# Recurrence with a decayed state: k normalised in channels by rows, as q is, instead of by transposes back

## The chip, the cores and the metric

One core of one Trainium2 chip. The metric is the device time of one execution in microseconds (us). The kernel before takes 2628.47 us, the median of 3 runs (2628.45 to 2629.53).

## The reference, cut to what matters

`x` is [4, 1024, 512], float32 throughout. Of one layer, the attention part is a linear recurrence with 16 heads of 128 channels:

```python
xn = layernorm(x)
q = silu(causal_dwconv(xn @ Wq, qconv_w, qconv_b))      # 4 taps along the tokens
k = silu(causal_dwconv(xn @ Wk, kconv_w, kconv_b))
v, beta, gate = xn @ Wv, sigmoid(xn @ Wb + bb), silu(xn @ Wg)
q = layernorm(q.reshape(B, L, H, 128)) * qn_w + qn_b    # over the 128 channels of a head
k = layernorm(k.reshape(B, L, H, 128)) * kn_w + kn_b
S = (1 - b_t) * S + b_t * outer(v_t, k_t); o_t = S @ q_t      # for each token t and head
s = (o * gate) @ Wo
g = silu(ffn of the half of the tokens with the highest scores, 0 for the others)
out = x + s * g
```

## The kernel before, in words

The kernel has four stages one after the other: the token stage (to about 130 us), the recurrence (to about 1850 us), the feed-forward part on the kept tokens, and the gated output projection. Only the recurrence, `stage_recurrence`, is touched.

It has 64 heads (4 sequences of 16), and a step for each. All five engines run the same list of steps, and each step works on four heads at once: A is the head of the step, B, C and D the heads 1, 2 and 3 steps older. A head's 1024 tokens are 8 chunks of 128 (`NC` = 8). "Channels" means that a tile has channels in its partitions and tokens along its rows; "tokens" means the other way. Each engine works in the order written in its `step`, and semaphores (`after_step`) tie the engines. In sequence 0, heads 0 to 15, the weights are split into a high and a low part on ScalarE and GpSimd (`w_hi`, `w_lo`, `wv_hi`, `wv_lo`) and stored in DRAM; the later sequences load the parts. At the start of each new sequence xn (`xt_hi`, `xt_lo`) is loaded again.

- **TensorE** in a step: projection of q for A in two halves (L1208 to L1210), transposes of q for B (`QT`), first half of the projection of k, transposes of C's tok_k back to channels (`KB`, semaphore k_back), second half, transposes of k for B to tokens (`KT`), updates of D (`UP`, L1269), scores of D (`SC`, L1281), projection of v for A (L1230 to L1232), the transpose of the rows 1/sigma and shift of q (L1293), outputs of D (`OUT`, L1303 and L1305). The six intermediate results share the two halves of `ps_work` in turn (`pos % 2`), and each waits until the result two before it is read.
- **VectorE**: convolution of k for A (L1005, three instructions), D's decayed state k_state (L1111; in the code it belongs to C and is done at the end of C's step), the ranking of tokens (L1128, or L1138 to L1146), v_beta (L1061), a scan that makes the decay matrix (L1072), q's scaling by rows (L1049, L1052), q's statistics (L1016), convolution of q (L1005), k's statistics from `tok_k` (L1016), six small instructions (L1028 to L1036), the states of D (L1089, L1093), scores times decays (L1098), shifts (L1042).
- **ScalarE**: silu of q and k (L929), bias and last tap (L895), `q_cm` and `k_cm` (L885; k_cm reads what KB left in PSUM), `tok_k` out of PSUM (L903), the copy of the rows to SBUF (L909) and their store and broadcast load (L912, L919), the normalisation of tok_k (L965), the copy of the outputs (L972) and their store, and the loads of decays and cumulated decays. All these DMAs are issued on ScalarE's queue.
- **GpSimd**: `tok_k` times kn_w (L786, waits for the second scaling of q), `q_cum` (L801), in sequence 0 `wv_lo` (L794) and `w_lo` (L809), plus kn_b (L813), the power that gives 1/sigma (L819), a scatter of token ids every second step (L834).

So q is normalised in channels: 1/sigma and shift of each token are transposed to rows, stored in DRAM and loaded back broadcast to all partitions, and VectorE multiplies and adds. k is normalised in tokens (ScalarE, a scale and bias for each token), and transposed back.

Of the kernel before, what the change touches and what calls it, by code (L numbers as in the profile page):

```python
# [7 lines left out]
ALU = mybir.AluOpType  # L8
# [4 lines left out]
P = 128  # L13
# [57 lines left out]
def stage_tokens(nc, s, a, scratch, keep):  # L71
# [3 lines left out]
    with ExitStack() as ctx:  # L75
# [6 lines left out]
        def sem(name):  # L82
# [26 lines left out]
            stats_done mean_done var_done rstd_done shift_done xn_done score_done t_done hi_done lo_done gate_mm  # L109
# [161 lines left out]
        def _(dve):  # L271
            def statistics(n, par):

                after(dve, S["mean_done"], n)
# [5 lines left out]
                dve.wait_ge(S["stats_done"], n + 1)  # L280
                for c in range(NC):
                    last = nc.vector.bn_aggr(mean_var[par][:, c], stats[:, c])
                last.then_inc(S["mean_done"], 1)
                dve.wait_ge(S["mean_done"], n + 1)
# [230 lines left out]
def stage_recurrence(nc, s, a, scratch, keep, kept):  # L515
# [7 lines left out]
    with ExitStack() as ctx:  # L523
# [6 lines left out]
        def sem(name):  # L530
# [9 lines left out]
        q_silu = two("q_silu", [P, L])  # L540
        q_rows = sb("q_rows", [P, 2, L])
# [10 lines left out]
        o_sb = two("o_sb", [P, NC, P])  # L552
# [4 lines left out]
        q_row_parts = sb("q_row_parts", [2 * NC, P])  # L557
# [19 lines left out]
            q_rows_turned q_rows_copied q_rows_stored q_rows_loaded k_back k_weighted k_tokens_done q_ready k_ready k_state_done v_beta_done  # L577
            dmat_done scores_mm scores_done updates_mm states_done outputs_mm outputs_done q_cum_done
            score_loaded greater_done ties_done slot_done id_done scattered"""
# [10 lines left out]
        decay_loaded = [sem(f"decay_loaded{i}") for i in range(2)]  # L590
        cum_loaded = [sem(f"cum_loaded{i}") for i in range(2)]
# [8 lines left out]
        QT, KB, KT, UP, SC, OUT = range(6)  # L600
# [165 lines left out]
        def _(pool):  # L766
# [11 lines left out]
            def step(u, par, split):  # L778
# [17 lines left out]
                if D_.live:  # L796

                    after_step(pool, "q_ready", D_.i)
                    after_pair(pool, cum_loaded[D_.par], D_.pair)
                    after_step(pool, "outputs_mm", D_.i - 1)  # L800
                    nc.gpsimd.tensor_tensor(q_cum[:], q_cm[D_.par][:], cum_all[D_.par][:], ALU.mult  # L801
                                            ).then_inc(S["q_cum_done"], 1)
# [13 lines left out]
                if B_.live:  # L816
                    after_step(pool, "small_done", B_.i, 6)
                    after_step(pool, "q_rows_turned", B_.i - 1)
# [41 lines left out]
        def _(act):  # L860
            act.wait_ge(keep["norm_loaded"], 16 * 6)

            def load_decay(par, i, pair):

                after_step(act, "dmat_done", i - 2)
                act.dma_start(decay_all[par][:], row(scratch["decay"], i).partition_broadcast(P)
                              ).then_inc(decay_loaded[par], 16)

            def load_cum(par, i, pair):
                after_step(act, "states_done", i - 2, NC - 1)  # L870
                after_step(act, "q_cum_done", i - 2)
                act.dma_start(cum_all[par][:], row(scratch["cum"], i).partition_broadcast(P)
                              ).then_inc(cum_loaded[par], 16)

            def step(u, par, odd, split):
                A_, B_, C_, D_, nxt = (At(u, par, lag, odd) for lag in (0, LAG_B, LAG_C, LAG_D, -1))
                proj_of = lambda pos: ps_proj[:, (par + pos) % 2]

                def ready(j, name_in, per, source, name_out, out):

                    after_step(act, name_in, C_.i, per)
                    after_step(act, "scores_mm", C_.i - 2)
                    if j == 0:
                        after_step(act, "q_cum_done", C_.i - 2)
                    nc.scalar.activation(out[:], source, ACT.Identity,  # L885
                                         bias=norm[:, j, 1:2], scale=norm[:, j, 0:1]).then_inc(S[name_out], 1)

                def tap(j):
# [5 lines left out]
                    after_step(act, ("q_silu", "k_turned")[j], A_.i - 1)  # L894
# [4 lines left out]
                def tokens():  # L899
                    after_step(act, "k_turned", B_.i)  # L900
                    after_step(act, "k_back", B_.i - 1)
                    after_step(act, "k_weighted", B_.i - 1)
                    nc.scalar.activation(tok_k[:], work(KT), ACT.Copy).then_inc(S["k_tok"], 1)  # L903

                def store_rows():

                    after_step(act, "q_rows_turned", B_.i)
                    after_step(act, "q_rows_stored", B_.i - 1, 16)
                    nc.scalar.activation(q_row_parts[:], work(SC)[0:2 * NC, 0:P], ACT.Copy  # L909
                                         ).then_inc(S["q_rows_copied"], 1)  # L910
                    after_step(act, "q_rows_copied", B_.i)
                    act.dma_start(row(scratch["q_rows"], B_.i).rearrange("(m p) -> m p", p=P), q_row_parts[:]  # L912
                                  ).then_inc(S["q_rows_stored"], 16)

                def load_rows():

                    after_step(act, "q_rows_stored", B_.i, 16)
                    after_step(act, "q_scaled", B_.i - 1, 2)
                    act.dma_start(q_rows[:].rearrange("p k t -> p (k t)"),  # L919
                                  row(scratch["q_rows"], B_.i).partition_broadcast(P)  # L920
                                  ).then_inc(S["q_rows_loaded"], 16)

                def silu(j):
                    n = "qk"[j]
                    after_step(act, n + "_conv", B_.i, PAD)
                    if j == 0:
                        after_step(act, "q_turned", B_.i - 2)
                        after_step(act, "q_ready", B_.i - 2)
# [933 lines left out]
```

## Time and profile before

| | |
|---|---|
| median of 3 runs | 2628.47 us |
| profiled execution | 2628.81 us |
| its span | 2627.0 us |
| mean granted clock of TensorE | 0.982 |
| TensorE busy | 2504.8 us (95%) |
| VectorE busy | 1813.8 us (69%) |
| ScalarE busy | 1083.8 us (41%) |
| GpSimd busy | 848.1 us (32%) |

The shares are means over the whole span, and the four stages differ. Busy times leave out waiting; a wait that an instruction meets after it has started counts as its own duration. In a row of the timeline, instructions of one kind that follow each other are merged (x8): the duration is from the first start to the last end.

### The profile page before, as it was taken

The page shows a single profiled execution, that of the slowest core. Times are in us where ns is not written, and L with a number is a line of the kernel's source. Part 1 is how long each engine was busy: PE and PEld are TensorE (multiplying, and loading weights), DVE is VectorE, ACT ScalarE, POOL GpSimd, SP SyncE. Part 2 cuts the span into 40 slices and gives each one's busy share as a digit, 9 for nine tenths or more (in the row PEclk, how much of TensorE's full clock was granted, in tenths as well). Part 3 has the DMA queues.
Part 4 walks back from the last instruction along what each step waited for, and adds up shares of the span by engine and source line. Part 5 has one row for each costly group of instructions (what it writes and reads, how often), then busy time and mean ns, then how long its engine had stood idle before and what let it go on. Part 6 is the DMA issues. An engine that isn't in the chain of part 4 may idle for free. (4 is left out here: it accounts for less than half of the span.)

```text
span 2627.0 us, 43782 instructions
## 1 busy us (share of the span) xinstructions
PE 2504.8 (95%) x15296; PEld 2215.4 (84%) x15296; DVE 1813.8 (69%) x3332; ACT 1083.8 (41%) x1513; POOL 848.1 (32%) x442
## 2 busy tenths in 40 slices
PE   4889999999999999999999999997899998999997
PEld 4778888889999989999989999996788887888886
DVE  5589999988988888889888989887421222433232
ACT  5454455444545444444444444443433323322221
POOL 1245545434343434343434343444100000211220
PEclk8989999999999999999999999998999999999998
DMA  7555555654445464444465444543561101431320
GB/s 272 171 177 170 192 186 176 211 192 161 160 153 168 160 224 160 165 163 152 160 215 179 155 162 158 171 154 105 164 224 49 64 32 64 135 138 49 112 87 25
DMA packets 232134, 395.10 MB, mean 150 GB/s; under 512 B 58358, under 2 KB 159990, under 8 KB 219130
## 3 DMA queue, kind: packets, MB, share of 16 engines
q1 hardware_dynamic: 125946, 192.21, 22.4%
q10 hardware_dynamic: 97408, 176.71, 19.9%
q0 software_dynamic: 8704, 25.19, 3.1%
q8 instruction: 45, 0.74, 0.1%
q14 instruction: 31, 0.25, 0.0%
HBM read 304.88 MB, written 97.55 MB: 153 GB/s over the span
## 5 line engine op out<-in xcount | busy, mean ns | idle before, releaser
L1005 DVE SCALAR_TENSOR_TENSOR xn_rows<-ps_proj,conv,xn_rows 128x1021 f32<-128x1021 f32 x381 | 486.6, 1277 | 11.6 <-ACT xn_rows L895 2.5
L1208 PE MATMUL ps_proj<-xt_hi,w_hi 128*128 128x512 f32 x1008 | 413.0, 410 | 14.5 <-DVE xn_rows L1005 8.1
L1210 PE MATMUL ps_proj<-xt_hi,w_lo 128*128 128x512 f32 x1008 | 397.9, 395 | 0.0
L1209 PE MATMUL ps_proj<-xt_lo,w_hi 128*128 128x512 f32 x1008 | 396.6, 393 | 0.0
L786 POOL TENSOR_TENSOR rc_k_state<-rc_tok_k,k_norm_rows 128x1024 f32<-128x1024 f32 x64 | 153.7, 2402 | 587.4 <-DVE rc_q_silu L1052 502.6
L1230 PE MATMUL ps_proj<-wv_hi,xt_hi 128*128 128x256 f32 x1024 | 294.9, 288 | 0.6 <-PEq L75 0.6
L1231 PE MATMUL ps_proj<-wv_lo,xt_hi 128*128 128x256 f32 x1024 | 289.5, 283 | 0.0
L1232 PE MATMUL ps_proj<-wv_hi,xt_lo 128*128 128x256 f32 x1024 | 289.4, 283 | 0.0
L1208 PEld LDWEIGHTS ps_proj<-xt_hi,w_hi 128*128 128x128 f32 x1008 | 191.1, 190 | 53.5 <-issue 11.7
L819 POOL TENSOR_TENSOR rc_rstd_shift<-rc_small,rc_minus_half 128x16 f32<-128x16 f32 x64 | 187.2, 2924 | 124.8 <-DVE rc_small L1036 124.8
L1210 PEld LDWEIGHTS ps_proj<-xt_hi,w_lo 128*128 128x128 f32 x1008 | 190.3, 189 | 42.7
L1209 PEld LDWEIGHTS ps_proj<-xt_lo,w_hi 128*128 128x128 f32 x1008 | 191.1, 190 | 35.8
L965 ACT ACTIVATE rc_tok_k<-rc_tok_k,rc_rstd_shift 128x128 f32<-128x128 f32 x512 | 204.2, 481 | 38.5 <-ACT rc_q_row_parts L909 38.5
L1642 DVE TENSOR_TENSOR ff_wide_lo<-ff_wide,ff_wide_hi 128x512 fp32r<-128x512 f32 x64 | 44.3, 692 | 247.7 <-ACT ff_wide_hi L1557 247.5
L909 ACT ACTIVATE rc_q_row_parts<-rc_ps_work 16x128 f32<-16x128 f32 x64 | 17.1, 267 | 467.2 <-PE rc_ps_work L1293 467.2
L1230 PEld LDWEIGHTS ps_proj<-wv_hi,xt_hi 128*128 128x128 f32 x1024 | 196.1, 192 | 1.0 <-issue 1.0
L1231 PEld LDWEIGHTS ps_proj<-wv_lo,xt_hi 128*128 128x128 f32 x1024 | 196.3, 192 | 0.0
L1232 PEld LDWEIGHTS ps_proj<-wv_hi,xt_lo 128*128 128x128 f32 x1024 | 196.0, 191 | 0.0
L1303 PE MATMUL rc_ps_work<-rc_v_beta,rc_scores 128*128 128x128 f32 x1024 | 191.6, 280 | 3.5 <-DVE rc_scores L1098 3.5
L1638 DVE TENSOR_TENSOR gt_wide<-gt_ps_turn,gt_gate 128x512 f32<-128x512 f32 x64 | 44.2, 691 | 194.4 <-ACT gt_gate L1550 194.4
L895 ACT ACTIVATE xn_rows<-ps_proj,conv 128x1024 f32<-128x1024 f32 x127 | 152.8, 1203 | 60.6 <-PE ps_proj L1210 60.3
L1305 PE MATMUL rc_ps_work<-rc_states,rc_q_cum 128*128 128x128 f32 x896 | 175.9, 279 | 0.0
(181 smaller groups left out, 5766.8 us busy)
## 6 DMA issues: line engine op xcount, KB each, us to landing
rc_q_rows<-scratch_q_rows ACTq DMA_DIRECT2D x64, 1024.0 KB, 4.9
rc_decay_all<-scratch_decay ACTq DMA_DIRECT2D x64, 512.0 KB, 3.7
rc_cum_all<-scratch_cum ACTq DMA_DIRECT2D x64, 512.0 KB, 3.9
scratch_o<-rc_o_sb ACTq DMA_DIRECT2D x64, 512.0 KB, 4.4
w_hi<-scratch_w_split SPq DMA_DIRECT2D x48, 512.0 KB, 4.1
w_lo<-scratch_w_split SPq DMA_DIRECT2D x48, 512.0 KB, 5.2
wv_hi<-scratch_wv_split SPq DMA_DIRECT2D x24, 512.0 KB, 3.9
wv_lo<-scratch_wv_split SPq DMA_DIRECT2D x24, 512.0 KB, 4.8
```

The costliest lines, as they stand in the source:

```text
L786: nc.gpsimd.tensor_tensor(k_tokens[:], tok_k[:], k_norm_rows[:, 0:1].to_broadcast([P, NC, P]), ALU.mult).then_inc(S["k_weighted"], 1)
L819: nc.gpsimd.tensor_tensor(rstd_shift[:, :, 0], small[:, 5], minus_half[:], ALU.pow).then_inc(S["rstd_done"], 1)
L965: last = nc.scalar.activation(tok_k[:, c], tok_k[:, c], ACT.Identity, bias=rstd_shift[:, 1, 1, c:c + 1], scale=rstd_shift[:, 1, 0, c:c + 1])
L1005: nc.vector.scalar_tensor_tensor(out=act_cm[j][:, back:], in0=projected[:, 0:L - back], scalar=conv[par][:, j, t:t + 1], in1=act_cm[j][:, ...
L1208: nc.tensor.matmul(out, hi, xt_hi[:, k, cols], start=k == 0, stop=False)
L1209: nc.tensor.matmul(out, hi, xt_lo[:, k, cols], start=False, stop=False)
L1210: last = nc.tensor.matmul(out, lo, xt_hi[:, k, cols], start=False, stop=k == KC - 1)
L1230: nc.tensor.matmul(out, xt_hi[:, k, cols], wv_hi[:, k], start=k == 0, stop=False)
L1231: nc.tensor.matmul(out, xt_hi[:, k, cols], wv_lo[:, k], start=False, stop=False)
L1232: last = nc.tensor.matmul(out, xt_lo[:, k, cols], wv_hi[:, k], start=False, stop=k == KC - 1)
L1303: last = nc.tensor.matmul(out, scores[:, c], values, start=True, stop=c == 0)
L1305: last = nc.tensor.matmul(out, q_cum[:, c * P:(c + 1) * P], states[:, c - 1], start=False, stop=True)
```

## The change

k is normalised in channels too. Its silu goes to a buffer `k_silu` of its own, the transpose L1293 turns rows of q and of k (32 columns instead of 16), they are stored together and loaded apart, and VectorE scales k as it does q, behind the convolution of k. ScalarE makes `k_cm` from it a step later (`ready_k`). The transposes KB are gone, with ScalarE's reading of them. tok_k is still made and normalised in tokens, for the updates. With five results left, the halves of `ps_work` alternate from step to step (`(par + pos) % 2`). `k_cm`, `decay_all`, `cum_all` and `o_sb` have one buffer instead of two. `decayed_state` for ScalarE is defined and not called; VectorE's instruction for it stays. In the token stage one semaphore takes the place of two.

```diff
-        k_cm = two("k_cm", [P, L])
+        q_silu, k_silu = two("q_silu", [P, L]), two("k_silu", [P, L])
+        q_rows, k_rows = sb("q_rows", [P, 2, L]), sb("k_rows", [P, 2, L])
+        k_cm = sb("k_cm", [P, L])
-        decay_all = two("decay_all", [P, L])
-        cum_all = two("cum_all", [P, L])
-        o_sb = two("o_sb", [P, NC, P])
+        decay_all = sb("decay_all", [P, L])
+        cum_all = sb("cum_all", [P, L])
+        o_sb = sb("o_sb", [P, NC, P])
-        QT, KB, KT, UP, SC, OUT = range(6)
+        QT, KT, UP, SC, OUT = range(5)
...
             def load_decay(par, i, pair):
-                after_step(act, "dmat_done", i - 2)
+                after_step(act, "dmat_done", i - 1)
...
             def load_cum(par, i, pair):
-                after_step(act, "states_done", i - 2, NC - 1)
-                after_step(act, "q_cum_done", i - 2)
+                after_step(act, "states_done", i - 1, NC - 1)
+                after_step(act, "q_cum_done", i - 1)
...
+                def ready_k():
+                    after_step(act, "k_scaled", D_.i, 2)
+                    after_step(act, "scores_mm", D_.i - 1)
+                    nc.scalar.activation(k_cm[:], k_silu[D_.par][:], ACT.Identity,
+                                         bias=norm[:, 1, 1:2], scale=norm[:, 1, 0:1]).then_inc(S["k_ready"], 1)
...
+                def load_rows(j, X):
+                    after_step(act, "rows_stored", X.i, 16)
+                    after_step(act, "qk"[j] + "_scaled", X.i - 1, 2)
+                    parts = row(scratch["rows"], X.i)[2 * L * j:2 * L * (j + 1)]
+                    act.dma_start((q_rows, k_rows)[j][:].rearrange("p k t -> p (k t)"), parts.partition_broadcast(P)
+                                  ).then_inc(S["qk"[j] + "_rows_loaded"], 16)
+                def decayed_state():
+                    after_step(act, "k_tokens_done", C_.i)
+                    after_step(act, "dmat_done", C_.i)
+                    for c in range(NC):
+                        last = nc.scalar.activation(k_state[C_.par][:, c], k_state[C_.par][:, c], ACT.Copy,
+                                                    scale=dmat[C_.par][:, c, P - 1:P])
+                    last.then_inc(S["k_state_done"], 1)
...
                 if B_.live:
                     silu(0)
+                if D_.live:
+                    ready_k()
+                if B_.live:
                     silu(1)
...
                 if C_.live:
-                    ready(0, "q_scaled", 2, q_silu[C_.par][:], "q_ready", q_cm[C_.par])
+                    ready_q()
+                    load_rows(1, C_)
...
-                if C_.live:
-                    ready(1, "k_back", 1, work(KB), "k_ready", k_cm[C_.par])
-                    load_cum(C_.par, C_.i, C_.pair)
                 if B_.live:
                     tokens()
                 if A_.live:
                     tap(1)
+                if C_.live:
+                    load_cum(C_.par, C_.i, C_.pair)
...
+            def scale(j, C_):
+                n = "qk"[j]
+                values, rows = (q_silu, k_silu)[j][C_.par], (q_rows, k_rows)[j]
+                after_step(dve, n + "_rows_loaded", C_.i, 16)
+                after_step(dve, n + "_turned", C_.i)
+                nc.vector.tensor_tensor(values[:], values[:], rows[:, 0], ALU.mult).then_inc(S[n + "_scaled"], 1)
+                after_step(dve, n + "_scaled", C_.i, 2, 1)
+                nc.vector.tensor_tensor(values[:], values[:], rows[:, 1], ALU.add).then_inc(S[n + "_scaled"], 1)
...
                 if A_.live:
                     convolve(1, A_, par)
                 if C_.live:
+                    scale(1, C_)
                     after_step(dve, "k_tokens_done", C_.i)
...
-                if C_.live:
-                    after_step(pe, "k_normed", C_.i)
-                    if first_done(D_.i):
-                        after_step(pe, "k_ready", 0)
-                    after_step(pe, "outputs_done", D_.i - 1)
-                    turn(work(KB), lambda c: tok_k[:, c]).then_inc(S["k_back"], 1)
...
                     after_step(pe, "k_silu", B_.i)
-                    after_step(pe, "stats_done", B_.i, 2, 1)
-                    turn(work(KT), lambda c: act_cm[1][:, c * P:(c + 1) * P]).then_inc(S["k_turned"], 1)
+                        after_step(pe, "outputs_done", D_.i - 1)
+                    turn(work(par, KT), lambda c: k_silu[B_.par][:, c * P:(c + 1) * P]).then_inc(S["k_turned"], 1)
...
                     after_step(pe, "k_state_done", D_.i)
-                    if C_.live:
-                        after_step(pe, "k_ready", C_.i)
+                    if B_.live:
+                        after_step(pe, "stats_done", B_.i, 2, 1)
```

## Rows read from the trace of the kernel before

**Rows 1.** The page, busy time: engine, us (share of the span), instructions
```profile
PE 2504.8 (95%) x15296; PEld 2215.4 (84%) x15296; DVE 1813.8 (69%) x3332; ACT 1083.8 (41%) x1513; POOL 848.1 (32%) x442
```
**Rows 2.** Windows: from:to, us, busy by engine, granted clock, DMA share, GB/s
```profile
186.40:522.70 336.30, 321.68 (x2174) 291.33 (x2173) 310.31 (x541) 161.39 (x221) 166.32 (x71) 0.99 0.57 187
...
1002.00:1369.20 367.20, 367.20 (x2536) 336.44 (x2534) 326.29 (x631) 170.16 (x238) 147.57 (x63) 1.00 0.50 167
```
**Rows 3.** Timeline of TensorE: start, us, engine, line, instruction, count
```profile
1581.60 0.27 PE L1293 MATMUL rc_ps_work<-ident,rc_rstd_shift 128*16 128x128 f32 x1
...
1590.57 1.03 PE L1184 MATMUL rc_ps_work<-ident,rc_q_silu 128*128 128x128 f32 x8
...
1594.21 1.03 PE L1184 MATMUL rc_ps_work<-ident,rc_tok_k 128*128 128x128 f32 x8
1595.00 0.48 PE L1208 MATMUL ps_proj<-xt_hi,w_hi 128*128 128x512 f32 x1
1595.33 0.40 PE L1209 MATMUL ps_proj<-xt_lo,w_hi 128*128 128x512 f32 x1
...
1597.86 1.03 PE L1184 MATMUL rc_ps_work<-ident,xn_rows 128*128 128x128 f32 x8
...
1602.00 0.36 PE L1230 MATMUL ps_proj<-wv_hi,xt_hi 128*128 128x256 f32 x1
...
1607.83 0.27 PE L1293 MATMUL rc_ps_work<-ident,rc_rstd_shift 128*16 128x128 f32 x1
```
**Rows 4.** Groups of VectorE, 1002.0 to 1369.2: count, busy, mean ns, idle before
```profile
L1016 DVE BATCH_NORM_STATS2 rc_stats<-rc_tok_k 128x6 f32<-128x128 f32 x112 | 23.1, 278 | 24.2 <-ACT rc_tok_k L903 24.2
L1052 DVE TENSOR_TENSOR rc_q_silu<-rc_q_silu,rc_q_rows 128x1024 f32<-128x1024 f32 x14 | 17.2, 1225 | 0.5
...
L1049 DVE TENSOR_TENSOR rc_q_silu<-rc_q_silu,rc_q_rows 128x1024 f32<-128x1024 f32 x14 | 17.0, 1213 | 7.0 <-DMA rc_q_rows<-scratch_q_rows 5.8 <-PE rc_ps_work L1184 1.2
```
**Rows 5.** Timeline of VectorE in two neighbouring steps, with idle time before
```profile
1573.76 1.65 DVE L1016 BATCH_NORM_STATS2 rc_stats<-rc_tok_k 128x6 f32<-128x128 f32 x8 [2.74 <-ACT rc_tok_k L903]
...
1591.47 1.23 DVE L1049 TENSOR_TENSOR rc_q_silu<-rc_q_silu,rc_q_rows 128x1024 f32<-128x1024 f32 x1 [1.03 <-DMA rc_q_rows<-scratch_q_rows]
1592.73 1.23 DVE L1052 TENSOR_TENSOR rc_q_silu<-rc_q_silu,rc_q_rows 128x1024 f32<-128x1024 f32 x1
1593.87 1.67 DVE L1016 BATCH_NORM_STATS2 rc_stats<-rc_ps_work 128x6 f32<-128x128 f32 x8
...
1599.99 1.65 DVE L1016 BATCH_NORM_STATS2 rc_stats<-rc_tok_k 128x6 f32<-128x128 f32 x8 [0.63 <-ACT rc_tok_k L903]
1601.67 0.19 DVE L1028 TENSOR_TENSOR rc_small<-rc_stats 128x16 f32<-128x16 f32 x1
```
**Rows 6.** Timeline of GpSimd around the same step
```profile
1576.32 2.91 POOL L819 TENSOR_TENSOR rc_rstd_shift<-rc_small,rc_minus_half 128x16 f32<-128x16 f32 x1 [3.54 <-DVE rc_small L1036]
...
1598.84 2.36 POOL L813 TENSOR_TENSOR rc_k_state<-rc_k_state,k_norm_rows 128x1024 f32<-128x1024 f32 x1
```
**Rows 7.** Timeline of ScalarE in the same step
```profile
1598.93 1.02 ACT L903 ACTIVATE rc_tok_k<-rc_ps_work 128x1024 f32<-128x1024 f32 x1 [2.44 <-PE rc_ps_work L1184]
```
**Rows 8.** Timeline of VectorE and GpSimd in the split stage
```profile
376.46 2.44 DVE L1029 TENSOR_TENSOR rc_small<-rc_stats 128x16 f32<-128x16 f32 x1
...
376.45 2.41 POOL L813 TENSOR_TENSOR rc_k_state<-rc_k_state,k_norm_rows 128x1024 f32<-128x1024 f32 x1
```
**Rows 9.** Waits in 186 to 523 us: us in total, times, longest
```profile
DVE rc_q_silu L1049 <- DMA rc_q_rows<-scratch_q_rows: 9.3, 6, 2.4
...
PE rc_ps_work L1293 <- DVE rc_rstd_shift L1042: 13.0, 9, 2.2
```
**Rows 10.** DMA issues: count, KB each, median us from issue to landing
```profile
rc_q_rows<-scratch_q_rows ACTq DMA_DIRECT2D x64, 1024.0 KB, 4.9
...
scratch_q_rows<-rc_q_row_parts ACTq DMA_DIRECT2D x64, 8.0 KB, 1.9
```
**Rows 11.** Waits of TensorE in 600 to 1600 us
```profile
PE ps_proj L1208 <- DMA xt_lo<-scratch_xt_lo: 4.4, 2, 2.2
```
**Rows 12.** Waits of TensorE in 1814 to 1850 us, the recurrence's tail
```profile
PE rc_ps_work L1269 <- ACT rc_k_cm L885: 4.3, 1, 4.3
```

More of the change, by code:

```diff
@@ L272, in statistics @@
             def statistics(n, par):
-                after(dve, S["mean_done"], n)
+                after(dve, S["stats_done"], 2 * n)
                 for c in range(NC):
@@ L798, in step @@
                     after_step(pool, "q_ready", D_.i)
[L799 removed]
+                    after_step(pool, "cum_loaded", D_.i, 16)
                     after_step(pool, "outputs_mm", D_.i - 1)
[L801 removed]
+                    nc.gpsimd.tensor_tensor(q_cum[:], q_cm[D_.par][:], cum_all[:], ALU.mult
                                             ).then_inc(S["q_cum_done"], 1)
@@ L876, in step, with ready_q @@
                 A_, B_, C_, D_, nxt = (At(u, par, lag, odd) for lag in (0, LAG_B, LAG_C, LAG_D, -1))
+                past = At(u, par, LAG_D + 1, odd)
                 proj_of = lambda pos: ps_proj[:, (par + pos) % 2]
-                def ready(j, name_in, per, source, name_out, out):
-                    after_step(act, name_in, C_.i, per)
+                def ready_q():
+                    after_step(act, "q_scaled", C_.i, 2)
                     after_step(act, "scores_mm", C_.i - 2)
[L883 to L886, printed above, removed]
+                    after_step(act, "q_cum_done", C_.i - 2)
+                    nc.scalar.activation(q_cm[C_.par][:], q_silu[C_.par][:], ACT.Identity,
+                                         bias=norm[:, 0, 1:2], scale=norm[:, 0, 0:1]).then_inc(S["q_ready"], 1)
@@ L909, in store_rows @@
[L909 to L921, printed above, removed]
+                    after_step(act, "rows_turned", B_.i)
@@ L967, in step, with work, first_kept_rows @@
                     last.then_inc(S["k_normed"], 1)
-                    load_rows()
+                    load_rows(0, B_)
+                if isinstance(D_.i, int) and D_.i == N - 1:
+                    first_kept_rows()
                 if D_.live:
                     after_step(act, "outputs_mm", D_.i)
-                    after_pair(act, o_stored[D_.par], D_.pair - 1)
-                    nc.scalar.activation(o_sb[D_.par][:], work(OUT), ACT.Copy).then_inc(S["outputs_done"], 1)
+                    after_pair(act, o_stored[past.par], past.pair)
+                    nc.scalar.activation(o_sb[:], work(par, OUT), ACT.Copy).then_inc(S["outputs_done"], 1)
                     after_step(act, "outputs_done", D_.i)
-                    act.dma_start(o_rows[:, :, bass.ds(D_.i * P, P)], o_sb[D_.par][:]).then_inc(o_stored[D_.par], 16)
-            def work(pos):
-                return ps_work[:, pos % 2]
-            def first_kept_rows(i):
-                if i == N + 1:
-                    act.wait_ge(S["k_turned"], N)
-                    kept.normalise(act, 0)
-            steps(act, step, first_kept_rows)
+                    act.dma_start(o_rows[:, :, bass.ds(D_.i * P, P)], o_sb[:]).then_inc(o_stored[D_.par], 16)
+            def work(par, pos):
+                return ps_work[:, (par + pos) % 2]
+            def first_kept_rows():
+                act.wait_ge(S["q_silu"], N)
+                act.wait_ge(S["k_silu"], N)
+                kept.normalise(act, 0)
+            steps(act, step)
         @block.vector
         def _(dve):
-            def work(pos):
-                return ps_work[:, pos % 2]
+            def work(par, pos):
+                return ps_work[:, (par + pos) % 2]
             def chunks(ap):
@@ L1086, in first_half @@
                     after_step(dve, "outputs_mm", D_.i - 1)
-                    after_pair(dve, cum_loaded[D_.par], D_.pair)
-                    updates = chunks(work(UP))
+                    after_step(dve, "cum_loaded", D_.i, 16)
+                    updates = chunks(work(par, UP))
                     nc.vector.tensor_copy(states[:, 0], updates[:, 0]).then_inc(S["states_done"], 1)
@@ L1178, in _, with work @@
         def _(pe):
-            def work(pos):
-                return ps_work[:, pos % 2]
+            def work(par, pos):
+                return ps_work[:, (par + pos) % 2]
             def turn(out, source):
@@ L1782, in build @@
         "ids": dram("ids", [s.B * s.L, 1], I32),
-        "q_rows": dram("q_rows", [s.N, 2 * s.L]),
+        "rows": dram("rows", [s.N, 4 * s.L]),
         "kept_x": dram("kept_x", [s.B * s.SEL, s.D]),
```

92 lines of the change are left out of this document (43 added, 49 removed).

## The prediction

> **What bounds the kernel now.** I read the page first, then the stages by windows, then one step on each engine. The page shows TensorE busy for 95% of the span [rows 1]; that is a mean over unlike stages, and only the recurrence (heads 0 to 63, from about 130 to 1850 us) is touched. The windows part it in two [rows 2]. From 1002.0 to 1369.2 us lie 14 steps of 26.23 us each, and TensorE is busy for all 367.20 us of them at a granted clock of 1.00: pure TensorE, with VectorE busy for 326.29. From 186.4 to 522.7 us lie 12 steps of 28.0 us, in which weights are still split into parts; TensorE leaves 14.6 us idle there, VectorE 26.0, and most of TensorE's idle time is a wait for VectorE's shift, 13.0 us in 9 waits [rows 9].
>
> The trace gives one period as the distance between the transposes L1293: 1581.60 to 1607.83 is 26.23 [rows 3]. In a plain step VectorE has only two kinds of gap: before the first scaling of q (the q_rows DMA) and before k's statistics (tok_k from ScalarE). In the 14 steps they come to 7.0 and 24.2 us [rows 4]; in a pair of neighbouring steps near 1590 us they are 2.74, 1.03 and 0.63 [rows 5]. So two steps of VectorE without those waits take 2x26.23 - 4.40 = 48.06 us, 24.03 a step (the 14 steps give 26.23 - 31.2/14 = 24.00). VectorE's whole reserve is 2.2 us a step. That is the number on which all hangs.
>
> **What the change removes.** Eight transposes of tok_k a step. Their block starts at 1594.21 and the next matmul at 1595.00; that matmul is followed by the next after 0.33 us where 0.23 is usual [rows 3]. So 0.79 + 0.10 = 0.89 us of TensorE a step go, and its period would be 25.34. ScalarE's copy k_cm stays, read from SBUF instead of PSUM, and ScalarE is busy for only 170.16 of 367.20 us [rows 2]: nothing. The transposed block of rows grows from 16 to 32 columns and stays one matmul of 128: nothing, as its 0.27 us [rows 3] would have to grow tenfold to matter.
>
> **What it adds.** On VectorE `scale(1)`: two TENSOR_TENSOR of 128x1024 f32 over two SBUF operands, the form of L1049 and L1052 (1213 and 1225 ns [rows 4]). Start to start they take 2.40 us, from 1591.47 to 1593.87 [rows 5], of which some 0.03 is the late start after a wait; I take 2.38. Nothing leaves VectorE: `decayed_state` is defined for ScalarE but no step calls it, so the k_state product L1111 stays. VectorE's period becomes 24.03 + 2.38 = 26.41, above the 25.34 of TensorE and above the 26.23 of today.
>
> Then VectorE has no wait left before k's statistics, and the next thing shows: GpSimd. It starts three products when L1052 ends (1593.96) and ends them at 1598.84 + 2.36 = 1601.20 [rows 5, 6]; VectorE without its 0.63 us wait would reach the small product L1028 at 1601.04. The split stage shows what an overlap does: L1029, as small as L1028 (0.19 us [rows 5]), takes 2.44 us and ends at 378.90 with GpSimd's L813, which ends at 378.86 [rows 8]. So L1028 is held for 1601.20 - 1601.04 = 0.16 us; rounding in the trace makes it 0.1 to 0.2, I take 0.1. The Trainium skill ("SBUF — State Buffer", Who interferes with whom) says that GpSimd and such a VectorE instruction hold one shared port pair in turn, each for a whole instruction; the trace agrees, by the 2.44 us just named.
>
> A plain step then takes 26.51, +0.28; 47 steps lie behind the split stage: **+13 us** (bounds +0.18 and +0.34 a step: +8 to +16).
>
> **Why nothing else is later.** Time 0 is the end of the convolution of k. VectorE, in its order and by these lengths: scaling k ends at 2.4, the decayed state at 3.5, the ranking at 4.7 or 5.7, v_beta at 5.9 or 6.9, the scan at 8.1 or 9.0, q's scaling at 10.4 or 11.4, q's statistics at 12.0 or 13.0, its convolution at 15.8 or 16.8, and k's statistics follow. TensorE, half a projection being 2.86 us and eight transposes 0.79 [rows 3]: q's projection ends at 5.7, its transposes at 6.5 (q_silu is there by about 4.5), k's projection at 12.3 or, held by v_beta, 12.7, k's transposes at 13.7 at the latest; tok_k is copied 1.02 us long after that [rows 7], by 14.9, and VectorE arrives at 15.8 or later. Updates need q's statistics read (13.0), scores need tok_k: both on time. V's projection, 5.8 us with what follows up to L1293 [rows 3], waits up to 0.4 us for q's convolution and ends about when the shift does, at 22.2. `ready_k` on ScalarE now stands between silu(0) and silu(1) and waits for k_scaled: 2.4, when silu(0) ends; silu(1) slips by 1.3 us, with k's transposes not before 12.3. `load_cum` waits for this step's states (20.9) with store_rows behind it on ScalarE's queue, which isn't wanted before 22.3; o_sb and the next silu stand behind that. `load_decay` waits for the scan (9.0) and is reached at 12. Single buffers thus cost nothing. The k_rows load is issued about 12 and wanted at 26: the 4.9 us to landing of its twin [rows 10] fit in. The q_rows load is wanted 2.4 us later than now, so its waits (1.03 in rows 5) go; if traffic makes it 1.5 us later still, they are back.
>
> **Split stage.** Each of 13 intervals gets 2.38 on a chain that is VectorE and GpSimd already: +30.9. In return the q_rows waits of the stage, 9.3 us in 6 waits [rows 9], none above 2.4, are covered. **+21.5 us.** TensorE's 0.89 is worth nothing there, since it waits. Bounds: +15 if a further 1 us of each pair hides, +31 if the q_rows load slips by as much.
>
> **Borders and tail.** At each new sequence TensorE waits for xt (4.4 us in 2 waits between 600 and 1600 us [rows 11]), and all behind it is late. VectorE reaches k's statistics over 1.2 us after tok_k, and can take so much of such a stall: -1.3 three times, **-4**. In the tail updates of head 62 waited 4.3 us for k_cm, because k_cm empties the PSUM half that they write [rows 12]; this wait falls with k_back, and followed through, outputs of 62 end about 7 us earlier; scaling k of head 61 costs 2.4, and the k_rows load of head 63, now exposed, is in that count: **-5** (0 to -8).
>
> **Sum.** The profiled execution took 2628.81 us beside a span of 2627.0, within 0.02% of the median 2628.47. 2628.8 + 13 + 21.5 - 4 - 5 = 2654.3.
>
> **Rivals.**
> (a) Faster: TensorE stays the bound because VectorE takes in k's scaling. For: TensorE is 95% busy, and VectorE is idle for 41 us of 367 [rows 2]. Against: its reserve in plain steps is 2.2 us, and from TensorE's shorter step only 25.34 - 24.03 = 1.31 us would be left; it decides only if both products together cost less than 1.31 us, where the rows say 2.38. Price: 47 x -0.89 = -42, split stage 0, tail -7: about 2580. Chance 0.07.
> (b) No change: the terms cancel (plain steps at +0.1, the split stage hiding half, tail and borders at their best): 2628.8 + 5 + 12 - 6 - 8 = 2632. Chance 0.07.
> (c) Much slower: k's products meet a GpSimd instruction. GpSimd is idle from the end of the power L819 (1579.23 [rows 6]), before k's convolution, until the scatter or q_scaled, so for it something must put GpSimd late, such as q_cum's wait for the single cum buffer. If each step lost one instruction of 2.4 us [rows 6]: +61 x 2.4, about 2800. By the skill's rule on the shared pair the loser stands still for the whole instruction, which is this price. Chance 0.02.
> (d) Late rows: 64 MB more through DMA queues whose share is 0.50 [rows 2], and a rows store of double size (8 KB so far, 1.9 us to landing [rows 10]). If every second step waits 1 us again: 30 x 0.8, 2654 + 24 = 2678. Chance 0.10.
> (e) The change isn't what it says, and the decayed state does leave VectorE: 26.41 less about 1.2 for a product of this form is 25.2, as much as TensorE; then about 2590. The diff speaks against it: 0.01.
>
> **Numbers.** The forecast (VectorE-bound, 2638 to 2672) holds 0.73, (a) to (e) the rest. Range: low end from the low bounds, 2628.8 + 8 + 15 - 6 - 8 = 2638, widened to 2634 toward (b); high end 2678 from (d). A difference under 0.2% (5.3 us) can't be told from none: slower is the forecast, (c) and (d), 0.85; same 0.07; faster (a), (e), 0.08.
>
> **What would show it.** Right: the period of plain steps in 26.4 to 26.6 with VectorE hardly idle; TensorE idle about 1.1 us a step, waiting for k's convolution, q's convolution or v_beta; no wait of k's statistics for tok_k; L1028 held a little in every step; split steps 1.6 to 2.4 us longer; GpSimd ending before k's products start. Wrong: plain steps of 25.3 (a); a new wait for k_rows, cum or the q_rows DMA (d); products of k lasting over 2 us (c). The step that I trust least is that two waits of VectorE vanish fully and nothing but 0.1 us takes their place.

## The result and the profile after

The changed kernel takes 2655.33 us, the median of 4 runs (2652.62 to 2659.00), beside 2628.46 of the kernel before (4 runs): a ratio of 1.0103, 95% interval 1.0086 to 1.0121. It is slower by 1.0%, as forecast; the predicted time was 2654. The profiled execution of the changed kernel is the slowest of the four: 2659.0 us, with a span of 2657.1 beside 2627.0 before. The accounts below are made on the two spans, 30.1 us apart; the medians are 26.9 apart, so about 3 us of the accounts belong to this one execution.

The page of the changed kernel, busy time by engine, answers to [rows 1]:

```profile
span 2657.1 us, 43238 instructions
PE 2489.1 (94%) x14784; PEld 2183.2 (82%) x14784; DVE 1974.9 (74%) x3460; ACT 1087.4 (41%) x1513; POOL 849.7 (32%) x442
```

TensorE has lost 512 matmuls, VectorE has gained 128 instructions and 161 us of busy time. The windows of the changed kernel (from:to, us, busy time of TensorE, weight load, VectorE, ScalarE, GpSimd, granted clock, DMA share, GB/s), first the split stage, then 12 plain steps, answer to [rows 2]:

```profile
186.20:543.10 356.90, 323.30 (x2077) 292.74 (x2078) 346.55 (x566) 162.74 (x221) 166.23 (x71) 0.96 0.62 210
1053.00:1368.70 315.70, 311.77 (x2077) 280.22 (x2077) 307.32 (x565) 146.38 (x204) 126.07 (x54) 1.00 0.60 200
```

The 12 split steps took 336.3 us before and take 356.9. In all of them TensorE now waits for VectorE's shift (us in total, times, longest, 186 to 543 us), where it was 13.0 us in 9 waits before [rows 9]:

```profile
PE rc_ps_work L1309 <- DVE rc_rstd_shift L1069: 32.6, 12, 4.7
```

So the lower granted clock of this stage, 0.96 beside 0.99, is not what makes it longer: TensorE has time left, and VectorE is busy for 346.55 of the 356.90 us and waits for nothing outside it but q's rows (2.0 us). A step with both of GpSimd's split products shows the chain as [rows 8] do, now with two small products of VectorE held one after the other:

```profile
387.82 2.44 DVE L1056 TENSOR_TENSOR rc_small<-rc_stats 128x16 f32<-128x16 f32 x1
390.18 2.42 DVE L1057 TENSOR_TENSOR rc_small<-rc_stats 128x16 f32<-128x16 f32 x1
...
387.82 2.39 POOL L807 TENSOR_TENSOR w_lo<-raw,w_hi 128x1024 fp32r<-128x1024 f32 x1
390.17 2.39 POOL L811 TENSOR_TENSOR rc_k_state<-rc_k_state,k_norm_rows 128x1024 f32<-128x1024 f32 x1
```

A plain step takes 315.70/12 = 26.31 us, and TensorE is no longer busy in all of it: 3.9 us of 315.7 are idle. VectorE is, but for the gaps within its own ranking. Its timeline over two neighbouring plain steps answers to [rows 5], and carries the result:

```profile
1535.91 1.22 DVE L1032 TENSOR_TENSOR rc_k_silu<-rc_k_silu,rc_k_rows 128x1024 f32<-128x1024 f32 x1
1537.16 1.23 DVE L1034 TENSOR_TENSOR rc_k_silu<-rc_k_silu,rc_k_rows 128x1024 f32<-128x1024 f32 x1
1538.30 1.22 DVE L1129 TENSOR_TENSOR rc_k_state<-rc_k_state,rc_dmat 128x1024 f32<-128x1024 f32 x1
...
1543.97 1.20 DVE L1032 TENSOR_TENSOR rc_q_silu<-rc_q_silu,rc_q_rows 128x1024 f32<-128x1024 f32 x1
...
1547.94 3.90 DVE L1022 SCALAR_TENSOR_TENSOR xn_rows<-ps_proj,conv,xn_rows 128x1021 f32<-128x1021 f32 x3
1551.76 1.63 DVE L1043 BATCH_NORM_STATS2 rc_stats<-rc_tok_k 128x6 f32<-128x128 f32 x8
1553.42 0.19 DVE L1055 TENSOR_TENSOR rc_small<-rc_stats 128x16 f32<-128x16 f32 x1
...
1578.41 1.64 DVE L1043 BATCH_NORM_STATS2 rc_stats<-rc_tok_k 128x6 f32<-128x128 f32 x8
1580.08 0.29 DVE L1055 TENSOR_TENSOR rc_small<-rc_stats 128x16 f32<-128x16 f32 x1
```

To be seen: the two products of k, 2.39 us start to start; no wait any more before q's scaling or before k's statistics, where [rows 5] have 2.74, 1.03 and 0.63; and the first small product, held for 0.10 us in the second step and not at all in the first. TensorE's transposes of the rows in the same stretch, to be compared with [rows 3]:

```profile
1532.27 0.27 PE L1309 MATMUL rc_ps_work<-ident,rc_rstd_shift 128*32 128x128 f32 x1 [0.22 <-DVE rc_rstd_shift L1069]
...
1558.21 0.27 PE L1309 MATMUL rc_ps_work<-ident,rc_rstd_shift 128*32 128x128 f32 x1
...
1584.89 0.27 PE L1309 MATMUL rc_ps_work<-ident,rc_rstd_shift 128*32 128x128 f32 x1
```

25.94 and 26.68 us: the step with the longer ranking is the longer one, which is VectorE's signature; TensorE's own steps were alike, 26.23 each.

An account of the spans, by the times of this transpose (64 a run, at the same point of every step):

| stretch | before, us | after, us | difference | predicted |
|---|---|---|---|---|
| split stage, 12 steps | 336.3 | 356.9 | +20.6 | +21.5 (13 intervals) |
| plain steps, 9 + 13 + 11 away from the borders | 865.7 | 867.4 | +1.7 | +0.28 each: +9 |
| around the three borders (7 + 3 + 3 steps) | 350.6 | 358.1 | +7.5 | +4 for these steps, less 4 |
| last three steps and tail of the recurrence | 110.6 | 110.8 | +0.2 | -5, +1 |
| all else | 963.8 | 963.9 | +0.1 | 0 |

### The profile page after: what moved, and what is told of

Read it like the earlier page. It is cut to its first block and busy times, and to the rows that moved or that the text cites. A ratio compares the mean times of both kernels' runs of the same rounds, so it can differ in the third digit from the quotient of the medians.

```text
span 2657.1 us, 43238 instructions
## 1 busy us (share of the span) xinstructions
PE 2489.1 (94%) x14784; PEld 2183.2 (82%) x14784; DVE 1974.9 (74%) x3460; ACT 1087.4 (41%) x1513; POOL 849.7 (32%) x442
## 3 DMA queue, kind: packets, MB, share of 16 engines
q1 hardware_dynamic: 125946, 192.21, 21.5%
## 5 line engine op out<-in xcount | busy, mean ns | idle before, releaser
L1022 DVE SCALAR_TENSOR_TENSOR xn_rows<-ps_proj,conv,xn_rows 128x1021 f32<-128x1021 f32 x381 | 486.8, 1278 | 11.6 <-ACT xn_rows L900 2.5
L913 ACT ACTIVATE rc_row_parts<-rc_ps_work 32x128 f32<-32x128 f32 x64 | 17.1, 267 | 489.3 <-PE rc_ps_work L1309 489.3
L1319 PE MATMUL rc_ps_work<-rc_v_beta,rc_scores 128*128 128x128 f32 x1024 | 202.1, 291 | 7.1 <-POOL rc_q_cum L799 5.7
L1321 PE MATMUL rc_ps_work<-rc_states,rc_q_cum 128*128 128x128 f32 x896 | 181.7, 286 | 0.0
L1319 PEld LDWEIGHTS rc_ps_work<-rc_v_beta,rc_scores 128*128 128x128 f32 x1024 | 160.5, 204 | 13.0 <-issue 8.1
```

The lines of the kernel that those rows point to most:

```text
L1022: nc.vector.scalar_tensor_tensor(out=act_cm[j][:, back:], in0=projected[:, 0:L - back], scalar=conv[par][:, j, t:t + 1], in1=act_cm[j][:, ...
L1319: last = nc.tensor.matmul(out, scores[:, c], values, start=True, stop=c == 0)
L1321: last = nc.tensor.matmul(out, q_cum[:, c * P:(c + 1) * P], states[:, c - 1], start=False, stop=True)
```

## The experiments

**The decayed state on ScalarE.** The function that the change defines and doesn't call is called, and VectorE's product goes:

```diff
                 if C_.live:
+                    decayed_state()
                     load_cum(C_.par, C_.i, C_.pair)
...
-                    nc.vector.tensor_tensor(k_state[C_.par][:], k_state[C_.par][:],
-                                            dmat[C_.par][:, :, P - 1:P].to_broadcast([P, NC, P]), ALU.mult
-                                            ).then_inc(S["k_state_done"], 1)
```

> The changed kernel, with k's decayed state taken from VectorE and made on ScalarE (8 activations of 128x128 a step, behind the last tap of k). Theory A, VectorE bounds the changed kernel: its period falls by the 1.14 us of that product, from 26.30 to 25.2, so that TensorE (25.3 by the sum) binds: about -0.95 us in each of some 45 plain steps and -1.14 in 13 steps of the split stage, 2655 - 43 - 15 = about 2597, clearly under the kernel before (2628). Rival B, the DMA traffic of k's rows or the new order on ScalarE sets the period: it stays at 26.3, and the time at 2650 to 2660. Rival C, GpSimd's hold on VectorE's small products takes the gain in the split stage: about 2612.

It takes 2604.45 us (6 runs, 2602.42 to 2608.43), a ratio of 0.9918 to the kernel before (0.9901 to 0.9935): VectorE bounded the changed kernel, and one product of 1.2 us off it turns the loss of 1.0% into a gain of 0.8%. A part of the gain lies at the borders between sequences, where TensorE's waits for xt fall from 17.0 to 8.5 us; why they do was not taken apart. Windows of this kernel, the split stage and 13 plain steps:

```profile
185.80:536.00 350.20, 319.99 (x2078) 290.84 (x2078) 334.03 (x554) 192.11 (x317) 166.35 (x71) 0.96 0.63 215
1029.20:1358.00 328.80, 328.80 (x2251) 301.85 (x2249) 319.35 (x599) 189.65 (x325) 136.15 (x58) 1.00 0.62 211
```

In plain steps TensorE is busy without a break again, at 328.80/13 = 25.29 us a step. In the split stage the gain is 6.7 us, not the 15 expected: only the steps with both split products fall, and VectorE waits for q's rows more in the others (7.8 us in 6 waits; 2.0 in 3 in the changed kernel).

**k's scaling left out.** Only to measure VectorE's added load by itself:

```diff
-                    scale(1, C_)
...
-                    after_step(act, "k_scaled", D_.i, 2)
+                    after_step(act, "k_silu", D_.i)
```

The load of k's rows, which waited for the scaling of the head before, here waits for the load before it.

> The changed kernel without VectorE's two products that scale k by its rows (k goes unscaled into k_cm; this part of the computation is left out); the rows of k are still made, stored and loaded. Theory A: these two products of 1.2 us are the whole loss. VectorE's period falls to 23.9, TensorE binds at 25.34, the step's floor that the prediction put at 26.23 - 0.89: -0.96 in 45 plain steps, -2.38 in 13 split steps: 2655 - 43 - 31 = about 2581. Rival B, traffic of the rows: it is all still there, so the time stays within 10 us of 2655.

2592.84 us (4 runs), ratio 0.9875 (0.9854 to 0.9896). Its 12 plain steps take 303.5 us, 25.29 each, with all the traffic of the rows still there:

```profile
182.30:523.40 341.10, 317.06 (x2077) 287.16 (x2078) 316.71 (x541) 162.75 (x221) 166.30 (x71) 0.97 0.64 219
1045.50:1349.00 303.50, 303.50 (x2078) 278.61 (x2077) 280.40 (x541) 145.64 (x204) 126.25 (x54) 1.00 0.63 215
```

So 25.29 is TensorE's floor without the transposes, 0.94 us under [rows 3]'s 26.23, where the prediction had 0.89. The whole stays 12 us above the 2581 that theory A gave. The split stage gives back only 15.8 of its 20.6 us and stays 4.8 above the 336.3 of the kernel before, which the added products don't explain. VectorE's waits for q's rows are back, and larger than the 9.3 us in 6 waits of [rows 9]:

```profile
DVE rc_q_silu L1035 <- DMA rc_q_rows<-scratch_rows: 15.0, 6, 3.5
```

Those 5.7 us more are of the size of what is missing. So the change made q's rows late too, as rival (d) had it, and in the changed kernel the two products of k hide it. The store of the rows takes 3.1 us from issue to landing (median; 1.9 before [rows 10]); with k's rows loaded in 64 KB (below) it is still 3.2, with the cumulated decays loaded later (below) 2.5. What part the double size of the store has in this wasn't tried.

**The load of the cumulated decays later.** In the account above the borders are where the prediction was off. The change moved this load within ScalarE's order, to just ahead of the store of the rows; here it goes behind the load of q's rows:

```diff
-                if C_.live:
-                    load_cum(C_.par, C_.i, C_.pair)
                 if B_.live:
                     store_rows()
...
                     load_rows(0, B_)
+                if C_.live:
+                    load_cum(C_.par, C_.i, C_.pair)
```

> The changed kernel with one move: ScalarE issues the load of the cumulated decays at the end of the step, behind the load of q's rows, instead of ahead of the store of the rows. At the borders between sequences TensorE waits for the second xt load: 17.0 us in 3 waits, where the kernel before had far less, and the early load of 0.5 MB is issued within 2 us of these loads. Theory A: that load in their way is what lengthens the waits, so they fall to about 2.2 us each and the time by 8 to 10 us, to 2646. Rival B: the waits come from the traffic in general (k's rows, the later load of q's rows): no change, 2652 to 2658.

2645.02 us (6 runs, 2641.54 to 2650.78), ratio 1.0071 (1.0053 to 1.0089): 10.3 us less than the changed kernel, from one issue moved, as theory A had it. Waits of TensorE over the whole run (us in total, times, longest), the changed kernel:

```profile
PE ps_proj L1226 <- DMA xt_lo<-scratch_xt_lo: 17.0, 3, 6.7
```

and the one with the late load:

```profile
PE ps_proj L1226 <- DMA xt_lo<-scratch_xt_lo: 7.4, 3, 2.8
```

In the changed kernel, at the third border, the load is issued at 1393.22, between the first xt loads (1392.09, 1392.75) and the second (1394.96, 1395.60):

```profile
1392.09 0.56 SPq L734 DMA_DIRECT2D xt_hi<-scratch_xt_hi  x1
1392.75 0.63 SPq L734 DMA_DIRECT2D xt_lo<-scratch_xt_lo  x1
1394.96 0.54 SPq L734 DMA_DIRECT2D xt_hi<-scratch_xt_hi  x1
1395.60 0.58 SPq L734 DMA_DIRECT2D xt_lo<-scratch_xt_lo  x1
...
1393.22 0.34 ACTq L870 DMA_DIRECT2D rc_cum_all<-scratch_cum  x1
...
1407.90 0.80 PE L1226 MATMUL ps_proj<-xt_hi,w_hi 128*128 128x512 f32 x1 [6.48 <-DMA xt_lo<-scratch_xt_lo]
```

TensorE gets the last half 12.3 us after its issue; in the kernel before it was 7.6 (issued at 1370.19, used at 1377.82, after a wait of 2.19). Over all three borders the six 512 KB loads of xt_lo take, from issue to landing (median, the last number), first in the kernel before, then in the changed one:

```profile
xt_lo<-scratch_xt_lo SPq DMA_DIRECT2D x6, 512.0 KB, 6.0
xt_lo<-scratch_xt_lo SPq DMA_DIRECT2D x6, 512.0 KB, 9.6
```

With the late load it is 8.2: better, but not yet what it was.

**k's rows in 64 KB.** The other candidate for the borders, and the test of traffic in plain steps. At the third border the changed kernel issues the load of k's rows at 1383.07, among the loads of xt and of the weights of 1382.30 to 1385.23, of which the last land only at 1398.06, so that the later loads of xt start into a backlog.

```diff
+                    width = (2 * L, P)[j]
-                    parts = row(scratch["rows"], X.i)[2 * L * j:2 * L * (j + 1)]
+                    parts = row(scratch["rows"], X.i)[2 * L * j:2 * L * j + width]
```

> The changed kernel with k's rows loaded for 128 tokens of the multiplier only, 64 KB instead of 1 MB a step (the rest of k_rows is filled once with 1.0, so k's scaling is left out in part); VectorE's instructions are the same. Theory A, in plain steps the added DMA traffic costs nothing and VectorE bounds: the pair of steps stays at 52.60 us, and only the borders may gain a few us: 2648 to 2655. Rival B, traffic is a part of the loss: the period of plain steps falls below 26.2, or the split stage loses over 5 us: under 2645.

2651.25 us (4 runs, 2644.99 to 2654.22), ratio 1.0086 (1.0067 to 1.0105). Its 12 plain steps:

```profile
1049.10:1364.80 315.70, 311.61 (x2077) 280.25 (x2077) 307.33 (x565) 146.36 (x204) 126.04 (x54) 1.00 0.51 163
```

The DMA share falls from 0.60 to 0.51 and the time is 315.70 us, to the hundredth that of the changed kernel: in plain steps traffic costs nothing. At the borders it does: TensorE's waits for xt are 8.5 us in 3 instead of 17.0. So the borders are contention, and either of the two edits takes out about half of the waiting. The whole gains 4 us, less than the borders (the 13 steps there fall by 9.2 us in its profiled run), since its split stage was 360.0 us in that run, 3 more than the changed kernel's; why was not followed up.

**w_lo behind the power.** A test of the chain through GpSimd in the split stage: GpSimd's product w_lo moves in its order from ahead of the last product of tok_k to behind 1/sigma.

```diff
-                    nc.gpsimd.tensor_tensor(w_lo[nxt.par][:], w_raw[nxt.par][:], w_hi[nxt.par][:].bitcast(F32),
-                                            ALU.subtract).then_inc(S["w_lo_done"], 1)
...
                     nc.gpsimd.tensor_tensor(rstd_shift[:, :, 0], small[:, 5], minus_half[:], ALU.pow
                                             ).then_inc(S["rstd_done"], 1)
+                    nc.gpsimd.tensor_tensor(w_lo[nxt.par][:], w_raw[nxt.par][:], w_hi[nxt.par][:].bitcast(F32),
+                                            ALU.subtract).then_inc(S["w_lo_done"], 1)
```

> The changed kernel, with GpSimd's w_lo (2.4 us, heads 1 to 15) moved in its order behind the power that gives 1/sigma. Theory A: in the split stage the chain runs from the end of q's scaling through GpSimd's products (four or five of 2.35 us) to VectorE's small products, which stand still until the last has ended; one product fewer in that chain is worth up to 2.35 us a step in 13 steps, and no step can come under VectorE's own 25.9 or 26.7: from about 29.7 on the mean to 27.5, 2655 - 28 = about 2627. Rival B, the split stage waits for something else (the rows of q, the weights' DMAs): under 10 us gained. Rival C: w_lo then meets the scaling of k on VectorE, whose two SBUF operands it would hold back for as long, so what is won at one place is lost at the other: 2645 to 2655.

2652.05 us (4 runs, 2647.75 to 2654.60), ratio 1.0090 (1.0072 to 1.0107): nearly nothing. The number fits rival B (under 10 us gained) and rival C alike; the mechanism is of rival C's kind, with another victim. The timeline of VectorE in one split step of this kernel, then GpSimd's:

```profile
382.57 2.44 DVE L1056 TENSOR_TENSOR rc_small<-rc_stats 128x16 f32<-128x16 f32 x1
...
389.18 1.73 DVE L1069 SCALAR_TENSOR_TENSOR rc_rstd_shift<-rc_small,rc_rstd_shift 128x16 f32<-128x16 f32 x1
...
394.64 1.22 DVE L1032 TENSOR_TENSOR rc_k_silu<-rc_k_silu,rc_k_rows 128x1024 f32<-128x1024 f32 x1
...
382.56 2.40 POOL L803 TENSOR_TENSOR rc_k_state<-rc_k_state,k_norm_rows 128x1024 f32<-128x1024 f32 x1
385.61 2.94 POOL L809 TENSOR_TENSOR rc_rstd_shift<-rc_small,rc_minus_half 128x16 f32<-128x16 f32 x1 [0.65 <-DVE rc_small L1063]
388.53 2.33 POOL L817 TENSOR_TENSOR w_lo<-raw,w_hi 128x1024 fp32r<-128x1024 f32 x1
```

w_lo ends at 390.86. The shift L1069, 0.17 us elsewhere, starts at 389.18 and ends at 390.91: it stood still for 1.56 us until GpSimd was through, while k's scaling starts too late to be met. The move gains 2.35 us at one place and loses 1.6 at another, 0.8 us a step; the split stage takes 347.5 us instead of 356.9, so it does hang on GpSimd's chain, for a third of the 28 us of theory A. The timed gain over the changed kernel is 3 us, within the spread of both; in the profiled run the steps at the borders took 2.6 us more.

**The decayed state on ScalarE in the kernel before.**

```diff
                 if A_.live:
                     tap(1)
+                if C_.live:
+                    decayed_state()
...
-                    nc.vector.tensor_tensor(k_state[C_.par][:], k_state[C_.par][:],
-                                            dmat[C_.par][:, :, P - 1:P].to_broadcast([P, NC, P]), ALU.mult
-                                            ).then_inc(S["k_state_done"], 1)
```

> The kernel before, with k's decayed state on ScalarE instead of VectorE. Theory A, plain steps of the kernel before are bound by TensorE and the split stage by the chain of VectorE and GpSimd: plain steps stay at 26.23, the 13 split steps lose up to 1.14 us each, but not under 26.3: 2628 - 10 to -15 = about 2616. Rival B, VectorE is no part of the bound in the split stage either: 2628, no change. Rival C, ScalarE's additional 3.2 us a step delay the store and load of q's rows: slower than 2628.

2643.31 us (6 runs, 2636.26 to 2645.15), ratio 1.0057 (1.0040 to 1.0074): slower, which no theory had by its mechanism. The split stage goes the way of theory A by half of what it gave: 330.1 us instead of 336.3, 6.2 less where 10 to 15 were expected. In the plain part most steps stay at 26.23, as theory A says, but from a certain point every fourth step takes 27.8 or more, and the wait in it is VectorE's:

```profile
DVE xn_rows L1016 <- issue: 24.1, 10, 2.6
```

Ten times VectorE waits 2.3 to 2.6 us, for nothing that the profile shows, at the first instruction of its loop body, which spans four steps. The kernel before and the changed kernel have no such row. Whether it comes from the jump back or from something else was not tried; so this run is not a measure of the edit alone. Rival C isn't settled by it: VectorE's waits for q's rows do grow, from 52.5 us in 32 to 98.4 in 32, but most plain steps keep their 26.23.

**Both gains together, and all three.** The decayed state on ScalarE and the late load:

> The changed kernel with both the decayed state on ScalarE and the load of cumulated decays at the end of the step. Theory A, the two gains are independent: at the borders TensorE still waited 8.5 us in 3 waits for xt with act_state, 7.4 with cum_late, so at most 2 to 5 us come on top of act_state: 2604.5 - 3 = about 2601. Rival B, they are one gain: 2604. Rival C, ScalarE now has the state and the load's issue behind each other and delays the rows' path: over 2606.

2584.98 us (5 runs, 2583.25 to 2590.53), ratio 0.9841 (0.9827 to 0.9856). This is the fastest kernel of the study, 1.6% under the kernel before and 19.5 us under the decayed state alone; 3 were expected. The profiled spans, 17.2 us apart, show where: 4.7 us lie ahead of the first transpose of rows, in the token stage, where the two kernels are the same, and so are no gain of the edit; 7.7 in the split stage (342.5 us instead of 350.2); the rest around the borders. VectorE's waits for q's rows fall with the late load, from 25.9 us in 14 to 15.5 in 8, so the load was in the way of the rows too, beside xt. That the two gains add up to more than their sum is measured; why is only argued by these waits. TensorE's waits for xt:

```profile
PE ps_proj L1223 <- DMA xt_lo<-scratch_xt_lo: 4.7, 3, 1.9
```

With w_lo moved as well:

> The changed kernel with three edits: decayed state on ScalarE, load of cumulated decays at the end of the step, w_lo behind the power on GpSimd. If the three gains add up: plain steps at TensorE's floor of 25.29, split steps nearer 27, 2601 - 20 = about 2580, the fastest so far. If w_lo's late place only moves the hold on the shared resource from VectorE's small products to k's scaling: about 2600, as act_state_cum_late.

2591.03 us (4 runs, 2589.75 to 2592.45), ratio 0.9861 (0.9846 to 0.9877): no gain from the third edit. The medians are 6 us apart, but the intervals of the two ratios overlap, and in the profiled runs all of the 4.9 us between the spans lies in the token stage, which the edit doesn't touch (first transpose of rows at 131.9 us instead of 127.0). The split stage took 341.3 us, as good as 342.5.

## Why the prediction was right, and where it wasn't

- *VectorE's reserve of 2.2 us a step decides, and 2.38 us more don't fit.* Right, and shown: the products take 2.39; without them, or with another product of VectorE gone, a plain step falls to TensorE's 25.29. Rival (a) needed both products under 1.31 us.
- *TensorE's 0.89 us is worth nothing now.* Right in kind: the floor moved by 0.94, and is reached only where VectorE is relieved. Of the sign "TensorE idle about 1.1 us a step" only 0.33 us shows as idle (3.9 of 315.7); the rest of the 1.0 us above the floor is in what the trace counts as busy, 311.77 us here beside 303.50 with k's scaling left out, for the same matmuls.
- *Plain steps +0.28.* Right sign, mis-sized: the term measured +0.05 to +0.08 (+1.7 us in 33 steps of the account; 26.31 against 26.23 in the windows), where 26.51 was forecast. VectorE's time without waits was taken too long. The waits were subtracted as the trace states them, from the end of the instruction before. But where there is no wait the next instruction starts ahead of that end: L1022 lasts 3.90 us from 1547.94, and L1043 starts at 1551.76, 0.08 before it ends. Three waits that vanish in a pair of steps give back 3x0.08 on top. And GpSimd holds the small product in only one of the two steps. 48.06 + 4.76 + 0.2 = 53.0 was the sum for a pair, 52.6 the measurement: 0.24 and 0.1 explain it but for less than 0.1. On the overlap the Trainium skill ("VectorE: DVE Perf Modes", The DRAIN you can't avoid) says that an instruction which isn't held starts before the one ahead is flushed; the trace agrees, with its 0.08 us.
- *Split stage +21.5, by +2.38 in 13 steps less the covered waits of 9.3.* Right: +20.6, in 12 steps (the 13th interval that was counted falls on the first border row of the account; for 12 the forecast is +19.3). The chain VectorE, GpSimd, VectorE is as described: L1056 takes 2.44 us there and ends with GpSimd's product. Shown in addition by w_lo behind the power, where the hold moves with the product that causes it. The waits for q's rows fell from 9.3 us to 2.0, nearly covered as said. That the rows would come later was weighed and taken for no part of this term; they do (k's scaling left out shows it), and the products hide it.
- *Borders -4.* Wrong, and the step that failed is this one: it let VectorE's lead absorb 1.3 us of each stall and took the stalls themselves as given. They grew, TensorE's waits for xt from 5.1 us in 3 to 17.0, and the steps around the borders cost +7.5 us, where the terms gave about none. Two mechanisms that were in the text at other places do it: `load_cum`, found harmless since nothing behind it on ScalarE's queue was wanted earlier, was looked at for its queue and not for what shares the DMA engines at that moment; and the added traffic of (d), which was weighed for the rows and not for xt. The late load brings the waits down to 7.4 us, k's rows in 64 KB to 8.5.
- *Tail -5.* Wrong by 4: with the last three steps -4 was forecast and +0.2 measured. The wait of the updates for k_cm (4.3 us [rows 12]) fell as said, though the scores waited 2.6 us in 2 for it, but outputs of head 62 then waited 5.7 us for q_cum, which stands behind the first product of head 63 on GpSimd and with it behind q's scaling; and the second product of k of head 63 was held for 2 us by GpSimd's last product. That is the mechanism of rival (c), in one step of 64; the GpSimd product (2.34 to 2.39 us elsewhere) had itself met the first product of k and took 1.0 us longer. That these two waits make up the 4 us is argued, not tested. VectorE, then GpSimd:

```profile
1864.60 3.26 DVE L1034 TENSOR_TENSOR rc_k_silu<-rc_k_silu,rc_k_rows 128x1024 f32<-128x1024 f32 x1
...
1863.44 3.34 POOL L811 TENSOR_TENSOR rc_k_state<-rc_k_state,k_norm_rows 128x1024 f32<-128x1024 f32 x1
```

- That the total came out within 1.4 us of the median is luck: the plain steps were too dear by over 7 us and the borders and the tail too cheap by about 12, and the profiled execution, on which these differences are read, is itself 3.7 us above the median. What the sum got right by itself is the split stage, and which engine binds.
- Of single buffers: nothing late in plain steps, as said; the load of the single `cum_all` now waits for the states of the head just before, and with its new place in ScalarE's order it is issued among the loads of xt, where it collides. Which of the two matters was not tried apart.

## What to carry to other kernels

Before work is moved off the busiest engine, count how much reserve the receiving engine has in the stage that matters: here 2.2 us a step beside 2.4 of new work, while its mean busy share of 69% looked roomy; and count it from start to start, as waits in a trace are dated from ends that overlap. Moving a further 1.2 us to an engine with much room (ScalarE, 41%) made the same change a gain of 0.8%. Where to place a bulk load that isn't urgent depends not only on what is behind it on its queue, but also on what else is on the DMA engines when it starts: one issue moved was worth 10 us here and 12 to 19 in the faster kernel.

## What the runs showed of the hardware

- VectorE's small shift over SBUF operands (0.17 us) and its small products (0.19) take up to 1.84 and 2.44 us while a GpSimd product runs, and end 0.05 us after it; in the split stage, reordering GpSimd's work mostly chose another victim. Large products are held alike: one of 1.22 us took 3.26 in the tail, and the GpSimd product beside it 3.34 instead of 2.34.
- Loads issued on two queues delay each other: 512 KB of xt_lo took 9.6 us to land instead of 6.0 when the cumulated decays and k's rows were loaded at the same time, and 8.2 with either of them out of the way; in plain steps, where nothing waited for a load, a DMA share of 0.60 instead of 0.51 cost nothing.
- VectorE waited 2.3 to 2.6 us at the head of a loop body in ten passes of one kernel, for no cause in the profile, and in neither of the two kernels compared here.
- In the split stage of the changed kernel TensorE's mean granted clock was 0.96, in a stage in which it idles 33.6 of 356.9 us; it was 0.99 with 14.6 of 336.3 idle [rows 2], and 1.00 in plain steps with 3.9 of 315.7 idle.
